# Queue order, x sums and spread maxima at the seam of an attention stage and a mixture of experts

## What was changed

The x sums of the last blocks (turns 6 and 7, and block 4 in the drain) go from GpSimd's queue to VectorE's. The spread of a maximum is a transpose in place of a matmul with the identity. The variance of a block is one matmul over two columns in place of two matmuls. The up product of the first unit is split off the gate product and stands later in the drain. The weight casts of turns 2 and 5 move among the exponentials of turns 3 and 6. The turn and drain queues of all engines are reordered.

```diff
...
             def turn(i, has):
-                if has(4):
+                if has(4) and i < 6:
                     x_sums(i - 4)
...
                 def deviation():
                     inverse_deviation_2(i - 2)
-                if i >= 2:
-                    (w_sums, w_low_blocks, w_low_sums)[(i - 2) % 3]((i - 2) // 3, deviation)
+                if i in (2, 5):
+                    w_sums((i - 2) // 3, deviation)
+                if i in (3, 6):
+                    w_low_blocks((i - 3) // 3, deviation)
+                if i in (4, 7):
+                    w_low_sums((i - 4) // 3)
+                    deviation()
             def drain():
                 inverse_deviation_h(6)
-                x_sums(4)
                 x_low(4)
...
                 nc.scalar.copy(tg[TX], ps_g[q % 2][:]).then_inc(g1_ready, 1)
+                if q > 0:
+                    first_products_up(q)
+
+            def first_products_up(q):
                 act.wait_ge(u_mm["p1"], q + 1)
...
                                              accum_out=rsum[:, j:j + 1]).then_inc(exp_done, 1)
+                        if j == 1 and i in (3, 6):
+                            w_high_blocks((i - 3) // 3)
+                if has(1):
+                    tx_of(i)
                 if has(2):
...
                     nc.scalar.activation(wrh, wr_raw[:], ACT.Copy, scale=scale[:, NW:NW + 1]).then_inc(wrh_ready, 1)
-                if i == 3:
-                    w_high_sums(0)
-                if i == 6:
-                    w_high_sums(1)
-                if has(1):
-                    tx_of(i)
                 if has(0):
...
                     x_copied(i - 3)
+                if i in (3, 6):
+                    w_high_sums((i - 3) // 3)
+                if has(3):
                     x_high(i - 3)
-                if i == 2:
-                    w_high_blocks(0)
-                if i == 5:
-                    w_high_blocks(1)
             def drain():
...
                 tx_of(8)
+                first_products_up(0)
                 x_copied(5)
...
                 route_inhibition(0)
+                route_weights(0)
                 hid_of(9)
-                route_weights(0)
                 gate11(0)
+                high11(0)
                 normalised_2(9)
-                high11(0)
                 x_high_sums(5)
+                gate22(0)
                 x_copied(6)
+                high22(0)
                 x_high(6)
+                gate21(0)
+                gate12(0)
                 normalised_2(10)
-                gate22(0)
+                high21(0)
+                first_products(1)
+                high12(0)
                 x_high_sums(6)
-                high22(0)
                 x_copied(7)
-                gate21(0)
                 x_high(7)
-                high21(0)
-                gate12(0)
-                first_products(1)
                 x_high_sums(7)
-                high12(0)
                 w_high_down(2)
...
             def variance_h(i):
                 dve.wait_ge(var_mm, i - 1)
-                nc.vector.tensor_scalar(veh[:], ps_var, LN_EPS, None, ALU.add).then_inc(veh_ready, 1)
+                nc.vector.tensor_scalar(veh[:], ps_var[:, 0:1], ps_var[:, 1:2], LN_EPS, ALU.add, ALU.add).then_inc(veh_ready, 1)
             def shift_2(i):
...
                     copy_probT(i, 3, has)
+                if has(4) and i >= 6:
+                    x_sums(i - 4)
                 if has(2):
...
                     router_weights_maximum()
-                if i in (1, 4, 7):
-                    weights_maximum((i - 1) // 3)
                 if i == 2:
...
                     statistics_h(i)
+                if has(5):
+                    read_logits(i - 5)
+                if i in (1, 4, 7):
+                    weights_maximum((i - 1) // 3)
                 if i in (2, 5):
...
                     w_in_place((i - 2) // 3)
-                if has(5):
-                    read_logits(i - 5)
                 if has(-1) and i != 0:
...
                 copy_probT(8, 1, has_of(8))
+                x_sums(4)
                 copy_probT(8, 3, has_of(8))
...
                 variance_h(9)
+                route_distances(0)
+                z_second(9)
                 statistics_2(8)
-                z_second(9)
-                route_distances(0)
-                shift_2(9)
                 sum_w(0)
                 hidden11(0)
+                shift_2(9)
                 attention_added(9)
                 x_sums(5)
+                sum_22(0)
                 statistics_2(9)
-                weights_scale(2)
+                sum_21(0)
+                hidden22(0)
                 shift_2(10)
-                w_in_place(2)
-                read_logits(4)
-                sum_22(0)
-                sum_21(0)
-                x_sums(6)
-                hidden22(0)
                 sum_12(0)
...
                 hidden12(0)
+                read_logits(4)
+                x_sums(6)
+                weights_scale(2)
                 sum_u2(1)
+                w_in_place(2)
                 x_sums(7)
...
                 sum_w(q)
-                if q == 2:
-                    route_zone(1)
                 if q == 3:
...
                 if q == 2:
+                    route_zone(1)
                     route_top(M1)
...
                 product(q, 0, "p1", ps_g[q % 2], True, g_mm)
+                if q > 0:
+                    products1_up(q)
+
+            def products1_up(q):
                 if q % 4 == 0:
-                    pe.wait_ge(wl_ready, e * 3 + 2)
+                    pe.wait_ge(wl_ready, q // 4 * 3 + 2)
                 since(pe, u21_ready, q)
...
             def variance(i):
                 pe.wait_ge(mu_ready, i - 1)
-                nc.tensor.matmul(ps_var, mean_w[:], mvh[:, 1:2], start=True, stop=False)
-                nc.tensor.matmul(ps_var, mean_w[:], dh2[:], start=False, stop=True).then_inc(var_mm, 1)
+                nc.tensor.matmul(ps_var, mean_w[:], mvh[:, 1:3], start=True, stop=True).then_inc(var_mm, 1)
             def mean(i, has):
...
                 since(pe, w_scaling, 5 * n - 4)
-                nc.tensor.matmul(ps_max(n), am[:, n:n + 1].broadcast_to([P, P]), ident[:], start=True, stop=True) \
-                    .then_inc(am_spread, 1)
+                nc.tensor.transpose(ps_max(n), am[:, n:n + 1].broadcast_to([P, P]), ident[:]).then_inc(am_spread, 1)
             def spread_router_maximum():
                 pe.wait_ge(wr_am, 1)
-                nc.tensor.matmul(ps_max_router, am[:, NW:NW + 1].broadcast_to([P, P]), ident[:], start=True, stop=True) \
-                    .then_inc(wr_spread, 1)
+                nc.tensor.transpose(ps_max_router, am[:, NW:NW + 1].broadcast_to([P, P]), ident[:]).then_inc(wr_spread, 1)
             def turn(i, has):
...
                     spread_router_maximum()
+                if has(2):
+                    attention_out(i, has)
                 if i in (1, 4, 7):
                     spread_maximum((i - 1) // 3)
-                if has(2):
-                    attention_out(i, has)
             def drain():
...
                 attend(8, has_of(8))
+                products1_up(0)
                 router(8)
...
                 products4(0)
+                products3(0)
+                products1(1)
                 transpose_x(10, has_of(10))
-                products3(0)
                 router(10)
-                products1(1)
                 products6(1)
...
                 n = weights_in(q)
-                if n is not None and q > 2:
+                if n is not None and q > 3:
                     spread_maximum(n)
...
                 down(s, i * 4 + 1)
-                if q == 2:
+                if q in (2, 3):
                     spread_maximum(n)
...
```

More of the change, by code:

```diff
@@ L177, in build @@
         sth = sb("sth", [P, 6])
-        mvh = sb("mvh", [P, 2])
+        mvh = sb("mvh", [P, 3])
+        dh2 = mvh[:, 2:3]
         muh = sb("muh", [P, 1])
-        dh2 = sb("dh2", [P, 1])
         veh = sb("veh", [P, 1])
@@ L193, in build @@
         ps_mu = bank[7][:, 0:1]
-        ps_var = bank[7][:, 1:2]
+        ps_var = bank[7][:, 1:3]
         ps_router = bank[7][:, 16:16 + CT * 2 * E]
@@ L492, in w_low_blocks, with w_low_sums @@
                 nc.gpsimd.tensor_tensor(l[:, W22], raw[:, 2:4, 256:512], h[:, W22], ALU.subtract).then_inc(raw_free, 1)
-            def w_low_sums(n, between=lambda: None):
+            def w_low_sums(n):
                 e, w = n // 3, n % 3
@@ L497, in w_low_sums @@
                 for n in range(4):
-                    if n == 2:
-                        between()
                     last = nc.gpsimd.tensor_tensor(wfl[e % 2][w][:, WS1 + n], sums_view(e % 2, w)[:, n],
@@ L737, in mean_of @@
                 since(act, var_mm, i - 1)
-                nc.scalar.activation(dh2[:], ps_mu, ACT.Square, bias=mvh[:, 0:1], scale=-1.0)
```

(3 more changed lines are left out.)

## What the kernel has to compute

```python
x = x + tanh(g_xattn) * xattn(layernorm(x), ctx)
x = x + tanh(g_ffn) * ffn(layernorm(x))

def xattn(input1, input2):          # per block b: 256 x 512, latent 128
    p = softmax(theta(input2)^T @ phi(input1));  t_x = p @ g(input1)
    h = relu((t_x - mean(t_x)) * rsqrt(var(t_x) + eps) * gamma + beta)   # mean, var over the whole block
    return out_w @ h + out_b + input2

def ffn(x):                         # Wg, Wu: 8 x 512 x 512, Wd: 8 x 512 x 512
    h = silu(x @ Wg[e]) * (x @ Wu[e])
    return sum_e weights[:, e] * (h @ Wd[e])       # weights from the router, golden_weights(x @ Wr)
```

## Baseline

| | us |
|---|---|
| median of 3 runs (lowest to highest) | 1099.96 (1099.84 to 1100.76) |
| the profiled execution, its own time | 1100.4 |
| its span in the profile | 1098.5 |
| TensorE busy | 1074.1 (98%) |
| VectorE busy | 642.0 (58%) |
| GpSimd busy | 493.0 (45%) |
| ScalarE busy | 428.7 (39%) |
| TensorE busy from 275 us to 1098 us | 820.85 of 823 |
| TensorE busy from 165 us to 192 us | 21.58 of 27 |

### Its profile

How to read it: one execution, slowest core, us unless ns; L and a number is a source line. 1 busy time by engine, 2 the same in 40 slices (tenths; PEclk the granted TensorE clock), 3 DMA queues, 4 the chain that set the end, 5 groups by cost and what they waited for, 6 DMA issues and landing times.

```text
span 1098.5 us, 13724 instructions
## 1 busy us (share of the span) xinstructions
PE 1074.1 (98%) x5078; PEld 516.2 (47%) x5078; DVE 642.0 (58%) x1108; ACT 428.7 (39%) x637; POOL 493.0 (45%) x460
## 2 busy tenths in 40 slices
PE   9998988899999999999999999999999999999999
PEld 6555554344444444444444444444444444444444
DVE  4878767787645554556455545555555555554444
ACT  4687764444314432433233423333233314432221
POOL 3379884556316631554135522563166316631111
PEclk9999999999999999999999999999999999999999
DMA  6121100111101110001001110111011101100112
GB/s 211 40 90 64 41 18 1 39 39 39 39 1 39 39 39 1 11 29 42 36 1 39 39 39 1 39 39 39 1 39 39 39 1 39 39 1 1 39 38 77
DMA packets 22209, 39.68 MB, mean 36 GB/s; under 512 B 2688, under 2 KB 3584, under 8 KB 22144
## 3 DMA queue, kind: packets, MB, share of 16 engines
q1 hardware_dynamic: 21008, 38.29, 10.5%
q10 hardware_dynamic: 1136, 0.53, 0.2%
HBM read 34.62 MB, written 4.19 MB: 35 GB/s over the span
## 4 chain that ended last, share of the span: by engine, by line
PE 85%; DVE 6%; POOL 3%; issue 2%; ACT 2%; DMA 1%; SPq 0%; DVEq 0%; POOLq 0%; ACTq 0%
PE bank L1376 16%; PE bank L1379 16%; PE bank L1378 16%; PE bank L1449 10%; PE bank L1448 10%; PE bank L1447 10%; PE bank L1525 1%; PE bank L1572 1%; PE bank L1536 1%; POOL xl L461 1%; PE bank L1485 1%; PE bank L1489 1%; PE bank L1514 1%; DMA tiles<-in_ctx_dram 1%; POOL wset L500 1%
## 5 line engine op out<-in xcount | busy, mean ns | idle before, releaser
L1376 PE MATMUL bank<-xh,wset 128*128 128x512 f16 x896 | 340.2, 380 | 7.3 <-DVE tiles L1001 1.9
L1378 PE MATMUL bank<-xl,wset 128*128 128x512 f16 x896 | 340.1, 380 | 0.0
L1379 PE MATMUL bank<-xh,wset 128*128 128x512 f16 x896 | 339.9, 379 | 0.0
L517 POOL TENSOR_TENSOR slot_l<-tiles,slot_h 128x512 f16<-128x512 f32 x128 | 148.2, 1158 | 420.3 <-ACT slot_h L681 420.1
L681 ACT CAST slot_h<-tiles 128x512 f16<-128x512 f32 x128 | 79.1, 618 | 395.6 <-PE bank L1449 164.1
L1447 PE MATMUL bank<-wset,slot_h 128*128 128x512 f16 (+1 forms) x516 | 194.7, 377 | 0.6 <-POOL slot_l L517 0.6
L1448 PE MATMUL bank<-wset,slot_h 128*128 128x512 f16 (+1 forms) x516 | 194.7, 377 | 0.0
L1449 PE MATMUL bank<-wset,slot_l 128*128 128x512 f16 (+1 forms) x516 | 194.7, 377 | 0.0
L1295 DVE SCALAR_TENSOR_TENSOR acc<-bank,coef,acc 128x512 f32<-128x512 f32 x127 | 94.8, 750 | 152.0 <-PE bank L1449 151.1
L1001 DVE TENSOR_TENSOR tiles<-bank,tiles 128x512 f32<-128x512 f32 x160 | 110.3, 689 | 80.6 <-PE bank L1379 43.5
L1004 DVE SCALAR_TENSOR_TENSOR tiles<-bank,h_scale,tiles 128x512 f32<-128x512 f32 x160 | 119.6, 747 | 57.9 <-PE bank L1379 57.3
(11 more groups left out here) (169 smaller groups left out, 1133.9 us busy)
## 6 DMA issues: line engine op xcount, KB each, us to landing
raw<-in_L_ffn_Wg_dram SPq DMA_DIRECT2D x8, 1024.0 KB, 5.2
raw<-in_L_ffn_Wu_dram SPq DMA_DIRECT2D x8, 1024.0 KB, 5.1
raw<-in_L_ffn_Wd_dram SPq DMA_DIRECT2D x8, 1024.0 KB, 5.2
tiles<-in_ctx_dram SPq DMA_DIRECT2D x8, 512.0 KB, 3.6
out_dram<-acc SPq DMA_DIRECT2D x15, 256.0 KB, 2.0
acc<-in_x_dram SPq DMA_DIRECT2D x7, 512.0 KB, 5.9
acc<-in_x_dram ACTq DMA_DIRECT2D x1, 512.0 KB, 4.3
wset<-in_L_xattn_ln_gamma_dram SPq DMA_DIRECT2D x1, 256.0 KB, 3.9
```

What stands on the lines that cost most here:

```text
L517: nc.gpsimd.tensor_tensor(slot_l[:, o], of, slot_h[:, o], ALU.subtract).then_inc(hl_ready, 1)
L1376: nc.tensor.matmul(ps[:], a, xh[:, form_x, k, tok], start=(fresh and k == 0), stop=False, skip_group_check=True)
L1378: nc.tensor.matmul(ps[:], a, xl[:, form_x, k, tok], start=False, stop=False, skip_group_check=True)
L1379: last = nc.tensor.matmul(ps[:], b, xh[:, form_x, k, tok], start=False, stop=(k == 1), skip_group_check=True)
```

## Expected

TensorE was taken to bound most of the span, from 275 us on, with winnable waits in the first 250 us. 5 + 1.5 + 4 + 1 + 3 = 14.5 us, less 2.5, gives 12 us: 1088.0 us, range 1082.5 to 1096.0.

## Measured

The kernel needs nearly the same time, 0.44% less.

The change makes the kernel 0.44% faster: 1095.08 us median (1094.48 to 1096.82, 5 runs) against 1099.84 us, a ratio of 0.9956 with a 95% interval of 0.9944 to 0.9967. The forecast was 1088.0 us, so 4.8 us came where 12 were expected.

What follows compares the result with a forecast made beforehand.

Steps and rivals of the forecast that it cites:

- Spreads, 3 us forecast: Maxima's spreads, mostly in the TensorE-bound part: one transpose pass for two fp32 passes, about 0.12 us saved in each of 25.
- Turns, 5 us forecast: Two turns: nearly all of the mean product's 3.7 us wait for logits goes, plus 1.7 us of half clock in one.
- Drain, 5.5 us forecast: Drain: 1.5 us from the first up product's wait for weight sums, 4 us from the last block's transposition wait for normalised_2.
- Unit 2, 1 us forecast: Unit 2: a sum's 1.9 us wait behind routing that moves back yields 1 us.
- The give-back, 2.5 us: Turns: 2.5 us deducted because VectorE and ScalarE are well loaded and two weight casts now stand among exponentials.

## Review

### Why the prediction was right in its direction and wrong in its size

The main cause of the measured gain is the spread of the maxima by transposes. With that alone taken back the kernel took 1099.13 us, a ratio of 0.9989 to the kernel before (0.9980 to 0.9998): 4.05 us of the 4.8 by the medians, and 2.4 us between executions at the same granted clock. All the rest of the change together is worth 0.2 to 2.2 us by that interval; 9 us net were forecast for it. In that rest is the merged variance, which the forecast left out: two fp32 passes fewer for each of eight blocks. Two such passes took 0.14 us from start to start, so it saves some 1.1 us of TensorE's time, an estimate; it was not run alone.

- **Spreads, 3 us forecast: right.** A spread took one pass in place of two, 0.16 us from start to start in place of 0.31. Taking the transposes back cost 2.4 us by the profiled spans. Where TensorE is bound, from the first down product on, the changed kernel is 2.3 us shorter, and 2.0 us of that go when the transposes are taken back, 0.10 us for each of 21 spreads. The Trainium skill, Perfetto Trace Analysis, section Transposes, asks for a transpose in place of a standard matmul where the operation is logically a transpose; the trace agrees, with 24 passes against 48.
- **Turns, 5 us forecast: this step failed.** The waits for the logits did go, and between the theta products (TensorE's first work of a turn) of turns 5 and 6 2.7 us were won. But the turns as a whole became 2.4 us longer; TensorE's waits in them grew from 8.2 to 12.1 us. The forecast took away waits, gave back a round sum for load, and did not ask what the moves put in which queue.
  - In turn 1 the weight maximum, now behind the block statistics, keeps TensorE waiting for 1.62 us, and in the profiled execution the next four products took 3.59 us at the half clock in place of 1.88. With that one move undone the kernel took 1093.68 us, and the drain began 3.2 us earlier.
  - Turn 7 became 3.2 us longer, by two delays one behind the other. The scores wait 2.38 us for theta, which ScalarE makes behind a 1.90 us cast of weight sums; and the third exponential waits 3.49 us for its row maximum (0.92 us before), because the x sums that went to VectorE stand ahead of that maximum. With the move in turn 1 undone and the cast moved away too, theta's wait fell to 0.59 us, but the exponential's grew to 3.81 us, the drain began only 0.35 us earlier than with the cast in place, and the time did not fall (1094.68 us against 1093.68). With the x sums alone moved behind the row maxima the exponential waited 1.00 us and turn 7 became 0.8 us shorter, with theta as late as it was; this kernel took 1096.23 us, no less than the changed one. Both together were not run.
  - In turn 6 the 1.8 us wait for the logits went, and the turn is as long as it was (19.66 and 19.63 us).
- **Drain, 5.5 us forecast: mis-sized.** It became 3.6 us shorter. The first up product's wait of 1.7 us went, and the wait before the last transposition fell from 4.35 to 1.07 us because 24 matmuls more were put ahead of it. That shortens TensorE's queue up to the wait and not the work of the other engines. The sums of block 7 on VectorE end at 198.2 us, and a router product behind them now waits 4.56 us, with products at half the clock again after it. With the logits read ahead of these sums the time did not change (1095.46 us); the wait moved on to the gate of unit 1, behind the same sums, and was 4.7 us. With block 6's sums made earlier the wait shrank to 2.92 us and the kernel took 1092.39 us, 1.3 us less than the same kernel without that move, though the intervals overlap. Block 7's sums started no earlier for it, as VectorE was still scaling weights ahead of them. So VectorE's queue sets the time there, and the order on TensorE only the place of the wait.
- **The sums of block 7 were slow themselves.** Four subtractions took 4.6 us from first start to last end where block 6's took 1.5, with GpSimd at work beside them. In the kernel with block 6's sums made earlier GpSimd was done sooner, the last two subtractions took 0.4 us each, and the four took 2.98 us: that is all of the 1.65 us by which TensorE's wait shrank. No run took GpSimd's work away altogether, so the full size of that cause is open.
- **Unit 2, 1 us forecast: missed.** The 1.9 us wait behind the routing is gone, but a wait of 1.6 us stands some us later, for a sum on VectorE behind the next weights' maximum, which itself had waited 2.32 us for its load.
- **The give-back, 2.5 us, was too small, and not for the reason named.** The casts among the exponentials cost nothing that the trace shows: in turn 6 ScalarE still waits 2.21 us behind them for a row maximum, which stands behind the x sums on VectorE. What was given back are other new gaps on TensorE: from 0 to 250 us its waits add up to 21.4 us after and 21.5 us before. How much the whole reordering of the drain is worth by itself was not run.

### What to carry to other kernels

A wait of the bottleneck engine is worth only what the chain that ends it can be shortened by: before counting it, follow the chain over the other engines, and see which wait would come next at the same place. Work that TensorE does in any case, like a second fp32 pass, counts where TensorE is bound, here 0.10 us for each spread, and is the safer part of such a change. Look at each queue from the side of what is put in, too: a maximum, a cast or a sum that is moved out of one chain's way stands in another's, and where two such delays follow one another in a turn, taking one away can win nothing.

### What the runs showed of the hardware

VectorE's subtraction of two 128 x 256 fp32 tiles took 0.41 us with GpSimd idle and 0.88 to 1.37 us beside GpSimd's own subtractions, which grew too: two of 1.15 us took 3.43 us together. GpSimd's timeline of the changed kernel beside the sums of block 7 (193.60 to 198.21 us):

```profile
192.41 3.43 POOL L515 TENSOR_TENSOR slot_l<-tiles,slot_h 128x512 f16<-128x512 f32 x2
195.80 0.84 POOL L456 TENSOR_TENSOR xl<-wset,xh 128x256 f16<-128x256 f32 x1
196.61 1.33 POOL L457 TENSOR_TENSOR xl<-wset,xh 128x512 f16<-128x512 f32 x1
```

The Trainium skill, SBUF — State Buffer, section SBUF: two separate sides, describes a port pair of VectorE and GpSimd that one instruction holds to its end, for VectorE's operations with two SBUF inputs against GpSimd's that read SBUF; the trace agrees in that both engines' instructions become longer, VectorE's by up to 0.96 us, less than the 1.15 us of one of GpSimd's.

A wait of 1.62 us ahead of the same four fp32 matmuls was followed by the half clock in one profiled execution (3.59 us) and by the full clock in another (1.90 us), so a gap of this size has no fixed price. The same holds for the 2.38 us wait ahead of the scores of turn 7: four products took 1.95 us behind it in one kernel and 3.53 us in another whose turns are the same.
